# A share of the expert combine moved from VectorE to GpSimd in a graph network with mixture-of-experts layers

**Profile.** One profiled execution on the slowest core, in us unless ns is written; L12 is line 12 of the kernel. 1 busy time (PEld: TensorE's weight loads), 2 busy tenths in 40 slices (PEclk: granted clock), 3 DMA queues, 4 the chain that ended last, 5 costly groups with the idle time before them and its releaser, 6 DMA issues. The chain is left out here.

```text
span 3509.9 us, 54776 instructions
## 1 busy us (share of the span) xinstructions
PE 2766.8 (79%) x12865; PEld 2272.9 (65%) x12866; DVE 1741.2 (50%) x4584; ACT 1185.5 (34%) x4291; POOL 1718.0 (49%) x1812
## 2 busy tenths in 40 slices
PE   1777788887876799999999536776777777768999
PEld 1556666666654688888888325555555555558888
DVE  5233454455456111111111636777777777766664
ACT  4000000000011222222222445665665556534554
POOL 2777777777770222222222057777777777500000
PEclk8888898889887899999999768888888888888999
DMA  6333333333330222222221534444444444300000
GB/s 210 105 109 113 111 110 110 110 110 109 110 110 23 87 87 84 87 85 86 89 81 42 184 112 109 110 109 111 110 109 109 110 110 110 85 23 15 19 19 20
DMA packets 157662, 328.30 MB, mean 94 GB/s; under 512 B 40129, under 2 KB 95323, under 8 KB 153356
## 3 DMA queue, kind: packets, MB, share of 16 engines
q0 software_dynamic: 85824, 236.38, 23.8%
q1 hardware_dynamic: 56192, 76.58, 6.5%
q10 hardware_dynamic: 15468, 13.35, 1.2%
HBM read 286.42 MB, written 41.86 MB: 94 GB/s over the span
## 5 line engine op out<-in xcount | busy, mean ns | idle before, releaser
L611 POOL DMA_INDIRECT G<-g_rows,srcT x784 | 742.4, 947 | 371.9 <-issue 229.4
L611 POOL DMA_INDIRECT G<-h_rows,srcT x784 | 751.8, 959 | 238.7 <-issue 237.2
L1798 PE MATMUL pS<-G,O 128*128 x2336 | 657.8, 449 | 37.6 <-issue 28.9
L804 PE MATMUL pS<-G,O 128*128 x2336 | 568.1, 407 | 119.1 <-SPq L791 69.6
L1798 PEld LDWEIGHTS pS<-G,O 128*128 128x128 f32 x2336 | 510.0, 221 | 186.3 <-issue 59.3
L804 PEld LDWEIGHTS pS<-G,O 128*128 128x128 f32 x2336 | 474.5, 205 | 209.2 <-issue 130.9
L1867 ACT ACTIVATE G<-G 128x32 f32<-128x32 f32 x2352 | 503.2, 307 | 0.0
L1465 ACT ACTIVATE HE<-pH,b1s 128x256 f32<-128x256 f32 x432 | 204.9, 474 | 583.4 <-PE pH L1427 583.4
L1427 PE MATMUL pH<-XT,w1s 128*128 128x256 f32 x1728 | 383.9, 380 | 1.4 <-SPq L1398 1.4
L1437 PE MATMUL pY<-w2s,HE 128*128 128x256 f32 x1728 | 381.9, 379 | 0.0
L1356 POOL DMA_INDIRECT y_rows<-YE,yidx x108 | 109.4, 1013 | 527.5 <-DVE YE L1492 511.1
(11 more groups left out here) (309 smaller groups left out, 3322.5 us busy)
## 6 DMA issues: line engine op xcount, KB each, us to landing
w1s<-in_W_dram SPq DMA_DIRECT2D x16, 1024.0 KB, 4.9
w2s<-in_W_dram SPq DMA_DIRECT2D x16, 1024.0 KB, 7.7
G<-h_rows,srcT POOLq DMA_INDIRECT x784, 2.8
Y<-y_rows SPq DMA_DIRECT2D x49, 256.0 KB, 4.6
G<-g_rows,srcT POOLq DMA_INDIRECT x784
g_rows<-OUT SPq DMA_DIRECT2D x49, 132.0 KB, 2.3
h_rows<-ACC SPq DMA_DIRECT2D x7, 896.0 KB, 4.1
out_dram<-X SPq DMA_DIRECT2D x48, 128.0 KB
```

What stands on the lines that cost most here:

```text
L611: pool.indirect_dma_start(out=G[:, c % (ring * Q), 0:width], out_offset=None, in_=rows, in_offset=bass.IndirectOffsetOnAxis(ap=srcT[:, c:c ...
L804: mm = nc.tensor.matmul(pS[k][:, 0:W], O[:, k, q, :], G[:, bass.ds((s % R0) * Q + q, 1), :].rearrange("p a d -> p (a d)"), start=(q == 0), ...
L1798: mm = nc.tensor.matmul(pS[:, bass.ds((w % BANKS) * BANK, NR)], O[:, k, q, :], G[:, bass.ds((s % R) * Q + q, 1), 0:NR].rearrange("p a d -> ...
```

**Starting point.**

| | us |
|---|---|
| median of 3 runs | 3512.94 (3511.36 to 3516.72) |
| span of the profiled execution | 3509.9 |
| combine block, first scaled add to the start of the last normalization | 1952.78 to 2040.44 |
| busy in the whole span: PE, DVE, ACT, POOL | 2766.8, 1741.2, 1185.5, 1718.0 |

**Task.**

```python
def _L0_ffn_ref(x, Wg, bg, W1, b1, W2, b2):
    B, S, D, H, E, K = (8, 1024, 256, 1024, 8, 2)
    gate_scores = jnp.einsum('bsd,ed->bse', x, Wg) + bg
    topk_scores, topk_idx = jax.lax.top_k(gate_scores, K)
    topk_probs = jax.nn.softmax(topk_scores, axis=-1)
    combine = jnp.sum(topk_probs[..., None] * jax.nn.one_hot(topk_idx, E, dtype=x.dtype), axis=-2)
    out = jnp.zeros_like(x)
    for e in range(E):
        h = jax.nn.relu(jnp.einsum('bsd,hd->bsh', x, W1[e]) + b1[e])
        y = jnp.einsum('bsh,dh->bsd', h, W2[e]) + b2[e]
        out = out + combine[..., e:e + 1] * y
    return out
...
x = x + _L0_gnn_ref(_layernorm(x, axis=-1), edge_index, L0_gnn_W, L0_gnn_b)
x = x + _L0_ffn_ref(_layernorm(x, axis=-1)[None], L0_ffn_Wg, L0_ffn_bg, L0_ffn_W1, L0_ffn_b1, L0_ffn_W2, L0_ffn_b2)[0]
x = x + _L1_gnn_ref(_layernorm(x, axis=-1), edge_index, L1_gnn_W, L1_gnn_a_src, L1_gnn_a_dst)
```

**Change tried.** For every odd tile GpSimd scales the first expert row in place in Y and then adds it to X, in two operations with a wait between them. VectorE keeps the first add of the even tiles, the second add of every tile and the moments; its second add of an odd tile waits for GpSimd's semaphore.

```diff
+                s_scaled = sem("s_scaled8")
+                s_odd = sem("s_odd8")
...
+                    @block.gpsimd
+                    def _(pool):
+                        for t in range(1, NT, 2):
+                            y = Y[:, t % SLOTS, 0]
+                            pool.wait_ge(s_y[t % SLOTS], 16 * (t // SLOTS + 1))
+                            nc.gpsimd.tensor_scalar(y, y, probs[:, 0, t:t + 1], None, ALU.mult).then_inc(s_scaled, 1)
+                            pool.wait_ge(s_scaled, t // 2 + 1)
+                            nc.gpsimd.tensor_tensor(X[:, t, :], X[:, t, :], y, ALU.add).then_inc(s_odd, 1)
...
                         def add1(t):
-                            dve.wait_ge(s_add0, t + 1)
+                            if t % 2:
+                                dve.wait_ge(s_odd, t // 2 + 1)
+                            else:
+                                dve.wait_ge(s_add0, t // 2 + 1)
                             nc.vector.scalar_tensor_tensor(out=X[:, t, :], in0=Y[:, t % SLOTS, 1], scalar=probs[:, 1, t:t + 1],
...
                         def sums(g):
                             t0, t1 = PF[g], PF[g + 1]
-                            add0(t0)
+                            if t0 % 2 == 0:
+                                add0(t0)
                             for t in range(t0 + 1, t1):
-                                add0(t)
+                                if t % 2 == 0:
+                                    add0(t)
                                 add1(t - 1)
```

**Outcome.** Run time stayed within half a per cent, up by 0.23%.

| | before | after |
|---|---|---|
| median | 3512.38 us (9 runs, 3507.26 to 3516.72) | 3520.79 us (9 runs, 3516.43 to 3523.54) |
| ratio | | 1.0023, 95% interval 1.0013 to 1.0032 |
| span of the profiled execution | 3509.9 us | 3516.3 us |
| combine block, first scaled add to first gather behind it | 1952.78 to 2047.20, 94.4 us | 1953.54 to 2049.80, 96.3 us |
| VectorE busy in that stretch | 67.85 us | 67.83 us |

The changed kernel is 8.4 us slower. The two profiled spans lie 6.4 us apart. The changed block starts 0.8 us later and takes 1.9 us more, but the stages between it and the last one give 2.0 us of that back, so that the last stage starts only 0.65 us later. The last stage, which begins 1,070 us behind the changed block and which the diff does not touch, then takes 5.8 us more.

A forecast was written before the change was run, and what follows sets the result against it. VectorE was taken to pace the combine stage first, then ScalarE and TensorE to set its end. Between minus 6.5 us (free overlap) and plus 4 us (hindrance), plus 1.5 us was set: 3514.5 us, range 3507 to 3524 us.

The forecast's parts named there:

- Taking 24 of 98 adds from VectorE is worth at most 6.5 us, for ScalarE and TensorE hold the end: Combine block: moving 24 scaled adds off VectorE wins at most 6.5 us, the last normalization starting near 2034 us.
- 0.40 was forecast: Combine block: each scaled add taken from VectorE costs it 0.40 us, though it runs 474 ns.
- The two engines hinder each other on SBUF, likelier than not: Combine block: GpSimd's operations hold up VectorE's adds, some 4 us lost; two to one against free overlap.
- Hindrance costs 0.6 us a pair of tiles against 0.4 us saved: Combine block: GpSimd's two operations per pair, half of their 1.15 us beside moments, cost VectorE 0.6 us, saving 0.4.
- 0.45 to 0.7: Combine block: estimated us for each new GpSimd operation, 1.15 us for an odd tile, 28 us in all.
- The time is that of before plus what the stage gains or loses: Whole program: the stage's change, set at plus 1.5 us, carries to the kernel's time, 3514.5 us.
- plus 1.5 us for the stage: Combine block: value set between minus 6.5 us with free overlap and plus 4 us with hindrance.
- no change within 0.2%: Whole kernel: verdict with chance 0.63, against 0.09 for faster and 0.28 for slower.

**Why the prediction was right about the stage and wrong about the end.**

**The main cause.** The changed kernel took 3520.79 us against 3512.38, ratio 1.0023 (1.0013 to 1.0032), and again 3520.11 against 3511.02, 1.0026 (1.0016 to 1.0036). Most of the loss lies in the last stage of the program, which the change does not touch: it takes 320.4 us in two profiles instead of 314.6 in two of the kernel before, and its granted clock is lower where the time is lost (0.90, 0.91 and 0.93 in three stretches where the kernel before had 1.00). Why the clock falls there in the changed kernel is not shown. The rest is small and lies in the combine stage, where the change wins nothing: VectorE is busy for 67.83 us in it after the change and for 67.85 us before, and the stage took 96.3 and 94.2 us against 94.4 and 94.8. Counted to the last normalization, three profiles with the changed block took 89.5, 87.4 and 91.7 us (the third with a memset behind the block), and five in which GpSimd computes nothing and VectorE keeps all adds took 85.9 to 88.0 us, so the change costs some 2.5 us there on average. The profiled spans lie 6.4 and 6.6 us apart and the medians 8.4 and 9.1: the profiled executions of the changed kernel, 3518.14 and 3517.67 us, lay 2.7 and 2.4 us below their medians. What the other executions lost on top stays open.

**"Taking 24 of 98 adds from VectorE is worth at most 6.5 us, for ScalarE and TensorE hold the end."** Right. With GpSimd's two operations left out and the adds gone all the same, VectorE's busy time fell by 8.9 us, 0.37 us an add (0.40 was forecast), and the stage from 94.4 to 87.8 us, by 6.6 us.

**"The two engines hinder each other on SBUF, likelier than not."** Right. The adds rose from 474 ns to 566 and 539 ns on average, one that started together with GpSimd's add took 1.00 us, and the moments stayed at 413 ns. With GpSimd running the same two operations on a tile of its own and VectorE keeping all 98 adds, VectorE's busy time rose by 9.4 us and the stage by 7.3 us. With memsets of the same length in their place, which read nothing, the adds took 475 and 477 ns. The Trainium skill, page "SBUF — State Buffer", section "Who interferes with whom", says that a VectorE instruction with two SBUF inputs contends with a GpSimd instruction that reads SBUF and not with one that only writes, and for the adds the trace agrees in both halves: 566 ns beside reading, 475 ns beside writing.

**"Hindrance costs 0.6 us a pair of tiles against 0.4 us saved."** Over-sized. It cost VectorE 8.9 us over 24 odd tiles (67.83 us of busy time against 58.94 with GpSimd's operations left out), 0.37 us each, as much as was saved. The two errors in this term went against each other: GpSimd's operations took 1.03 and 0.75 us and not 0.45 to 0.7, so 1.78 us an odd tile instead of 1.15, but VectorE lost only a fifth of that and not half. The rows point to why: GpSimd waited 39.9 us for loads, VectorE's moments ran beside it unhindered (413 ns), and the long adds stand where both engines had tiles ready; how much each of these is worth was not measured.

**"The time is that of before plus what the stage gains or loses."** This step failed. It gave plus 1.5 us for the stage, which the profiles bear out (plus 1.9 and minus 0.6 us in the two pairs), but the measured 8.4 us were forecast neither in the number, 3514.5 us, nor in the verdict, no change within 0.2%. The sum took every stage behind the change as a constant. The last stage has two forms, 314.5 and 320.4 us, that differ from one point on: TensorE has waited 8.76 us for VectorE's normalized tile, and the granted clock of the 13.4 us that follow shortly after is 1.00 in one and 0.90 in the other. That is 1.7 us; three later places add 0.9, 1.6 and 1.6 us. The range reached to 3524 us and held the time, but by luck: it was that wide for a hindrance in the combine stage, and the time was lost elsewhere.

**Where does the long form come from?** It does not need GpSimd's work: it is there with both operations left out, and that kernel took as long as the kernel before (ratio 1.0000) though its stage was 6.6 us shorter. A GpSimd program in the block is not enough: with one that only waits, the last stage took 314.5 us and the ratio was 0.9999. A later start is not enough: the kernel before with a memset behind its block, its stage 2.1 and 2.9 us longer, kept 314.5 and 314.4 us. And it isn't fixed to the change: the changed kernel with such a memset had 314.9 us, and a ratio of 1.0012 (1.0002 to 1.0022), less than without it. Two explanations are left. One is the fine timing of the stages, which the change happens to hit. The other is scatter between executions, which does occur: in a stage some 800 us ahead of the combine block, where the programs are the same, the granted clock over the same 45 us was 0.64 in one profile and 0.54 in another, and the combine block began some 5 us later. Against scatter as the whole cause stands that on one chip nine executions of the changed kernel took 3517.67 us or more, and thirty of the kernel before 3514.80 or less. The mechanism is argued, not shown. Each form rests on one profile per kernel, two for the kernel before and the changed kernel.

**What to carry to other kernels.**

Work that is moved from VectorE to GpSimd isn't off VectorE while both read SBUF: price it by GpSimd's own time (here 1.03 us for a scale and 0.75 us for an add of 256 columns, against 0.40 us for both in one on VectorE), and look at whether VectorE's operations of two inputs grow beside it. When a change of a few microseconds is judged by the time of the whole program, compare the later stages as well, since one that waits and resumes may get another clock. A difference of 0.2% says little of the change itself until the stage has been compared by itself.

**What was not expected of the hardware.**

- GpSimd's memsets, which read nothing, left VectorE's adds at 475 ns but stretched the small operations with a scalar from 170 ns to 463 and 426 ns on average. They stand in the chain that publishes the normalization values, and the stage took 96.2 us, as long as the longer of two profiles with the real operations.
- GpSimd took 1032 ns for a scale of 256 columns and 751 ns for the add of two tiles: the operation with one input was the slower one.
- TensorE's last stage took some 314.5 or 320.4 us for the same instructions, with a lower granted clock in the long form. One kernel with work left out of an earlier stage had the long form, and one with work added to the changed kernel had the short one.
- A stage ahead of the combine block, with the same program in both, had a granted clock of 0.64 in one profile and 0.54 in another.
